# Filling the attention stacks from SBUF, and weighing two key tiles side by side

**Profile.** One profiled execution on the slowest core, in us unless ns is written; L12 is line 12 of the kernel. 1 busy time (PEld: TensorE's weight loads), 2 busy tenths in 40 slices (PEclk: granted clock), 3 DMA queues, 4 the chain that ended last, 5 costly groups with the idle time before them and its releaser, 6 DMA issues.

```text
span 330.1 us, 6315 instructions; the slowest of 8 cores (326.2 to 330.1 us)
## 1 busy us (share of the span) xinstructions
PE 308.3 (93%) x2502; PEld 223.1 (68%) x2502; DVE 214.5 (65%) x423; ACT 186.4 (56%) x343; POOL 70.0 (21%) x73
## 2 busy tenths in 40 slices
PE   8979799999999999998999999999999999989980
PEld 4868778989989988977854444444444445668970
DVE  4674836235256775893279888888888873665576
ACT  1537869369568077146204777777777777433440
POOL 2131200820950134144300000000000000020462
PEclk9998979999999999999999999999999999997996
DMA  7920054000001000029640122111211100000001
GB/s 171 305 69 1 4 222 127 2 0 0 2 0 34 0 0 3 1 74 317 197 131 2 38 69 57 39 39 52 58 39 38 38 3 0 2 0 2 0 3 64
DMA packets 15584, 18.16 MB, mean 55 GB/s; under 512 B 1857, under 2 KB 12993, under 8 KB 15554
## 3 DMA queue, kind: packets, MB, share of 16 engines
q1 hardware_dynamic: 15552, 17.75, 17.9%
q10 hardware_dynamic: 2, 0.00, 0.0%
HBM read 12.47 MB, written 5.24 MB: 54 GB/s over the span
## 4 chain that ended last, share of the span: by engine, by line
PE 80%; DVE 11%; ACT 4%; issue 3%; POOL 2%; DVEq 0%; POOLq 0%; ACTq 0%
PE banks L105 13%; PE banks L107 13%; PE banks L106 13%; PE banks L1334 11%; PE banks L1306 9%; PE banks L1323 8%; PE banks L1240 4%; PE banks L1189 2%; DVE maxima L891 2%; ACT f L521 2%; DVE x_in L99 1%; POOL vh L488 1%; PE banks L1343 1%; PE banks L1195 1%; PE banks L1088 1%
## 5 line engine op out<-in xcount | busy, mean ns | idle before, releaser
L654 ACT ACTIVATE probs<-banks 128x512 f32<-128x512 f32 x128 | 75.9, 597 | 46.4 <-PE banks L1323 42.4
L891 DVE TENSOR_REDUCE maxima<-banks 128x1 f32<-128x1024 f32 x64 | 77.9, 1223 | 21.7 <-PE banks L1306 19.9
L1323 PE MATMUL banks<-q_stack,k_stack 98*128 98x512 bf16 x128 | 48.5, 384 | 0.4 <-ACT probs L654 0.4
L1334 PE MATMUL banks<-probs,vh 128*32 128x128 f32 x1024 | 41.2, 279 | 0.0
L1334 PEld LDWEIGHTS banks<-probs,vh 128*32 128x32 f32 x1024 | 24.1, 109 | 24.7 <-issue 14.3
L1306 PE MATMUL banks<-k_stack,q_stack 96*128 96x512 bf16 x128 | 38.4, 381 | 1.9 <-DVE maxima L891 0.7
L714 DVE TENSOR_TENSOR wide_lo<-f,wide_hi 128x512 fp32r<-128x512 f32 x32 | 24.1, 759 | 22.6 <-ACT wide_hi L514 22.6
L488 POOL COPY vh<-rows_v 128x128 f32<-128x128 f32 x16 | 4.7, 296 | 107.1 <-PE banks L1334 107.1
L1240 PE MATMUL banks<-wqk_hi 128*128 128x512 f32 x95 | 26.1, 413 | 0.0
L521 ACT ACTIVATE f<-banks,columns 128x512 f32<-128x512 f32 x20 | 13.9, 697 | 19.6 <-PE banks L107 15.2
L1323 PEld LDWEIGHTS banks<-q_stack,k_stack 98*128 98x128 bf16 x128 | 13.1, 103 | 17.1 <-issue 8.8
(11 more groups left out here) (217 smaller groups left out, 690.2 us busy)
## 6 DMA issues: line engine op xcount, KB each, us to landing
k_stack<-k_rows SPq DMA_DIRECT2D x16, 192.0 KB, 2.6
k_rows<-k_parts SPq DMA_DIRECT2D x4, 384.0 KB, 3.3
q_stack<-q_rows SPq DMA_DIRECT2D x16, 96.0 KB, 2.0
x_in<-in_x SPq DMA_DIRECT2D x4, 256.0 KB, 5.3
w_raw<-in_W2T SPq DMA_DIRECT2D x1, 1024.0 KB, 9.2
w_raw<-in_W3T SPq DMA_DIRECT2D x1, 1024.0 KB, 11.5
xT_raw<-in_U SPq DMA_DIRECT2D x1, 1024.0 KB, 8.3
qk<-in_U SPq DMA_DIRECT2D x1, 1024.0 KB, 5.5
```

The lines of the kernel that those rows point to most:

```text
L654: act.activation(probs[:, n % (2 * T), :], banks[:, ST + n % 2, :], ACT.Exp).then_inc(exp_done, 1)
L891: dve.tensor_reduce(maxima[:, j % 2, q:q + 1], banks[:, 2 * ((step - 1) % 2):2 * ((step - 1) % 2) + 2, :], AX.XY, ALU.max).then_inc(max_re ...
L1323: pe.matmul(banks[:, ST + n % 2, :], k_stack[0:rows, slot, P * kt:P * kt + P], q_stack[0:rows, slot, :], start=True, stop=True).then_inc(s ...
L1334: mm = pe.matmul(banks[VW * u:VW * u + VW, PV + j % 2, 0:QUARTER], vh[:, j % 2, kt, :], probs[:, (T * j + kt) % (2 * T), QUARTER * u:QUART ...
```

**Starting point.**

| | us |
|---|---|
| median of 3 runs | 331.78 (331.61 to 331.97) |
| the profiled execution, its own time | 331.86 |
| its span on the slowest core (others from 326.2) | 330.1 |
| TensorE busy | 308.3 (93%) |
| VectorE busy | 214.5 (65%) |
| ScalarE busy | 186.4 (56%) |
| share of the chain that ended last: TensorE | 80% |
| stretch 190 to 260 (heads only): TensorE / VectorE / ScalarE busy of 70.00 | 68.97 / 59.00 / 51.44 |

**Computes.**

```python
xn = layer_norm(x, g1, b1)
q = (xn @ Wq).reshape(B, S, H, dk).transpose(0, 2, 1, 3)     # H = 16, dk = 16, S = 1024
k = (xn @ Wk).reshape(B, S, H, dk).transpose(0, 2, 1, 3)
v = (xn @ Wv).reshape(B, S, H, dk).transpose(0, 2, 1, 3)
scores = jnp.einsum('bhqd,bhkd->bhqk', q, k) / np.sqrt(dk)
attn = jax.nn.softmax(scores, axis=-1)
o = jnp.einsum('bhqk,bhkd->bhqd', attn, v)
o = o.transpose(0, 2, 1, 3).reshape(B, S, D) @ Wo
```

**Change tried.** The stacks in SBUF are filled from the parts in SBUF, with three loads for q (each part broadcast to the 3, 2 or 1 places it takes) and three for k; there are no rows in DRAM. FILL_LOADS goes from 38 to 12. For all heads but the last two, the values of two key tiles are weighed at once: column groups 0 and 1 take the even tile with 256 queries each, groups 2 and 3 the odd tile. Even and odd tiles are added when the head is transposed, now by two products with a matrix of two identities (128 x 64, made by GpSimd) instead of one transpose.

```diff
+        fold_ident = sb("fold_ident", [P, 2 * VW])
...
-                                          ("o_out", [P, 2, QUARTER], F32)])
+                                          ("o_out", [P, 2, 2 * QUARTER], F32)])
...
-        q_dram = nc.dram_tensor("q_rows", [D, NPOS, HALF], BF16).ap()
-        k_dram = nc.dram_tensor("k_rows", [D, NPOS, S], BF16).ap()
...
 
         def last_out(n, t):
             return banks[:, LAST_BANK[n][t], 0:D]
+        def weighed_columns(j):
+            return slice(0, 2 * QUARTER if j < NH - DIRECT else QUARTER)
+
+        def turned_head(j):
+            first = weighed_columns(j).stop
+            return banks[:, PV + j % 2, first:first + P]
+
         HEAD0 = 2 * TH + 1
 
         def step_base(j):
...
 
         @block.sync
         def _(sp):
-            def store_unit(n):
-
-                which, m, c, _ = UNITS[n]
-                own = unit_parts(n)
-                sources = ((own, own[:, 0:2, :], own[:, 0:1, :]) if which else
-                           (own[:, 0:1, :].to_broadcast([P, 3, HALF]), own[:, 1:2, :].to_broadcast([P, 2, HALF]),
-                            own[:, 2:3, :]))
-                sp.wait_ge(part3_done, n + 1)
-                for first, many, src in zip((0, 3, 5), (3, 2, 1), sources):
-                    sp.dma_start((q_dram, k_dram)[which][P * m:P * m + P, first:first + many,
-                                                         HALF * c:HALF * c + HALF], src).then_inc(unit_stored[n], 16)
-
-            def load_stack(stack, rows, sems, j):
-                sp.dma_start(stack[0:STACK, j % SLOTS, :], rows[DK * j:DK * j + DK, :, :]
-                             .rearrange("r a s -> (r a) s")).then_inc(sems[j % SLOTS], 16)
+            def load_keys(j):
+                m, row, to = j // (NH // K), DK * (j % (NH // K)), 0
+                for many in range(PARTS, 0, -1):
+                    sp.dma_start(k_stack[to:to + DK * many, j % SLOTS, :],
+                                 k_parts[row:row + DK, PARTS * m:PARTS * m + many, :]).then_inc(k_loaded[j % SLOTS], 16)
+                    to += DK * many
+
+            def load_queries(j):
+                m, row, to = j // (NH // K), DK * (j % (NH // K)), 0
+                for n in range(PARTS):
+                    many, part = PARTS - n, PARTS * m + n
+                    sp.dma_start(q_stack[to:to + DK * many, j % SLOTS, :],
+                                 q_parts[row:row + DK, part:part + 1, :].to_broadcast([DK, many, HALF]))\
+                        .then_inc(q_loaded[j % SLOTS], 16)
+                    to += DK * many
 
             def load_shift(j):
 
...
             sp.wait_ge(tile_ready, CUT_H1[1] + K)
             load_weights(sp, "Uo")
 
-            for n in range(EARLY_UNITS):
-                store_unit(n)
-            sp.wait_ge(unit_stored[2], 3 * 16)
             sp.wait_ge(tile_ready, CUT_A)
+            sp.wait_ge(part3_done, 3)
             for j in range(SLOTS):
-                load_stack(q_stack, q_dram, q_loaded, j)
-            store_unit(4)
-            for n in (0, 4):
-                sp.wait_ge(unit_stored[n], 3 * 16)
+                load_queries(j)
+            sp.wait_ge(part3_done, 5)
             for j in range(SLOTS):
-                load_stack(k_stack, k_dram, k_loaded, j)
-                if j == 1:
-                    store_unit(5)
-            for n in (1, 3, 5):
-                sp.wait_ge(unit_stored[n], 3 * 16)
+                load_keys(j)
+            sp.wait_ge(part3_done, len(UNITS))
             load_shift(0)
             for j in range(NH):
                 if j == SLOTS:
...
                     load_shift(j + 1)
                 if j + SLOTS < NH:
                     sp.wait_ge(st_ready, T * (j + 1))
-                    load_stack(q_stack, q_dram, q_loaded, j + SLOTS)
-                    load_stack(k_stack, k_dram, k_loaded, j + SLOTS)
+                    load_queries(j + SLOTS)
+                    load_keys(j + SLOTS)
             for t in range(TH):
                 sp.wait_ge(out_done, t + 1)
                 sp.dma_start(outb[:, t, :], y_rows[:, t, :]).then_inc(out_stored, 16)
...
             pool.affine_select(out=ident[:, :], in_=ident[:, :], compare_op=ALU.not_equal, fill=1.0, base=0,
                                pattern=[[-1, P]], channel_multiplier=1).then_inc(ident_ready, 1)
             pool.memset(ones_line[:, :], 1.0).then_inc(ident_ready, 1)
+            pool.wait_ge(ident_ready, 1)
+            pool.tensor_tensor(fold_ident[:, :], ident[:, 0:2 * VW], ident[:, 2 * VW:P], ALU.add).then_inc(prepared, 1)
             for g in range(PAIRS):
                 ln_in.roots(pool, g)
             for part, value in zip(v, (1.0, 0.0)):
...
                 act.wait_ge(pv_done, 4 * (j + 1))
                 if j >= 2:
                     act.wait_ge(o_turned, j - 1)
-                act.activation(o_out[:, j % 2, :], banks[:, PV + j % 2, 0:QUARTER], ACT.Copy).then_inc(o_copied, 1)
+                columns_of = weighed_columns(j)
+                act.activation(o_out[:, j % 2, columns_of], banks[:, PV + j % 2, columns_of], ACT.Copy).then_inc(o_copied, 1)
 
             def attention_hi(k):
                 act.wait_ge(aoT_ready, k + 1)
...
 
             def divide_head(j):
 
-                turned = banks[:, PV + j % 2, QUARTER:QUARTER + P].rearrange("p (u r) -> p u r", u=TH)
+                turned = turned_head(j).rearrange("p (u r) -> p u r", u=TH)
                 dve.wait_ge(o_turned, j + 1)
                 dve.reciprocal(inv_sum[:, j % 2, :], turned[:, :, DK]).then_inc(inv_done, 1)
                 if j >= NH - DIRECT:
...
             mlp_out(0, range(TH))
             hidden_2(1)
 
-            FILL_ROWS, FILL_LOADS, FILL_MAXIMA, FILL_TAIL = (8, 3), 38, 3, (14, 3, 5)
+            FILL_ROWS, FILL_LOADS, FILL_MAXIMA, FILL_TAIL = (8, 3), 12, 3, (14, 3, 5)
 
             def fill(bank, many):
 
...
 
                 slot = j % SLOTS
                 if q == 0:
-                    pe.wait_ge(q_loaded[slot], 16 * (j // SLOTS + 1))
-                    pe.wait_ge(k_loaded[slot], 16 * (j // SLOTS + 1))
+                    pe.wait_ge(q_loaded[slot], 16 * PARTS * (j // SLOTS + 1))
+                    pe.wait_ge(k_loaded[slot], 16 * PARTS * (j // SLOTS + 1))
                 if step <= 2:
                     pe.wait_ge((av_copied, rest_done)[step - 1], (T // 2, len(UNITS))[step - 1])
                 else:
...
 
             def weigh_values(j, kt):
 
-                pe.wait_ge(exp_done, T * j + kt + 1)
+                pe.wait_ge(exp_done, T * j + kt + 2)
                 if kt == 0:
                     pe.wait_ge(vh_ready, j + 1)
                     if j >= 2:
                         pe.wait_ge(o_divided, j - 1)
-                for u in range(4):
-                    mm = pe.matmul(banks[VW * u:VW * u + VW, PV + j % 2, 0:QUARTER], vh[:, j % 2, kt, :],
-                                   probs[:, (T * j + kt) % (2 * T), QUARTER * u:QUARTER * u + QUARTER],
-                                   start=kt == 0, stop=kt == T - 1)
-                if kt % 2 == 1:
-                    mm.then_inc(pv_done, 1)
+                if j >= NH - DIRECT:
+                    for n in (kt, kt + 1):
+                        for u in range(TH):
+                            mm = pe.matmul(banks[VW * u:VW * u + VW, PV + j % 2, 0:QUARTER], vh[:, j % 2, n, :],
+                                           probs[:, (T * j + n) % (2 * T), QUARTER * u:QUARTER * u + QUARTER],
+                                           start=n == 0, stop=n == T - 1)
+                else:
+                    for u in range(TH):
+                        n, half = kt + u // 2, 2 * QUARTER * (u % 2)
+                        mm = pe.matmul(banks[VW * u:VW * u + VW, PV + j % 2, 0:2 * QUARTER], vh[:, j % 2, n, :],
+                                       probs[:, (T * j + n) % (2 * T), half:half + 2 * QUARTER],
+                                       start=kt == 0, stop=kt == T - 2)
+                mm.then_inc(pv_done, 1)
 
             def transpose_head(j):
 
                 pe.wait_ge(o_copied, j + 1)
-                pe.transpose(banks[:, PV + j % 2, QUARTER:QUARTER + P], o_out[:, j % 2, :], ident[:, :])\
-                    .then_inc(o_turned, 1)
+                if j >= NH - DIRECT:
+                    pe.transpose(turned_head(j), o_out[:, j % 2, 0:P], ident[:, :]).then_inc(o_turned, 1)
+                    return
+                by_block = turned_head(j).rearrange("p (h b r) -> p b h r", h=2, b=2)
+                for b in range(2):
+                    mm = pe.matmul(by_block[:, b, :, :], o_out[:, j % 2, P * b:P * b + P],
+                                   fold_ident[:, :].rearrange("p (h r) -> p h r", h=2), start=True, stop=True)
+                mm.then_inc(o_turned, 1)
 
             def last_head(n):
 
...
                     pe.wait_ge(wo_added, K + 1)
                     pe.wait_ge(inv_done, NH - 1)
                 for u in range(TH):
```

(14 more changed lines are left out.)

**Predicted.** TensorE was taken to set the period in the loop, and DMA to hold up the hand-over. The sum 331.8 - 5.4 + 0 = 326.4 us was put at 326.0, as halved products may give more; range 321.5 to 329.5.

**Outcome.** The kernel needs nearly the same time, 0.39% more.

| | before | after |
|---|---|---|
| median, us | 331.61 (9 runs, lowest 330.28) | 332.88 (9 runs, lowest 331.86) |
| ratio to before, 95% interval | 1 | 1.0039 (1.0023 to 1.0055) |
| from the first fill to the first maximum tile, us | 8.6 on all cores | 3.6 to 4.9 by core |
| from the first maximum tile to the last transpose, us | 119.8 on all cores | 124.9 to 125.1 |
| a head in the loop, us | 6.73 | 7.04 |

The kernel became slower by 0.4%, 1.3 us (0.8 to 1.8). In some executions one die of the chip or both ran at a lower granted clock and took longer (one of after took 353.93 us), and all ratios and intervals here leave these out. The profiled execution of after took 331.86 us, the fastest of its nine, as long as the profiled one of before; the page is of core 3, with a span of 330.1 us.

What follows compares the result with a forecast made beforehand.

Steps and rivals of the forecast that it cites:

- What bounds the kernel: In the loop over heads, TensorE was said to set the period; a head took 6.7 us.
- The hand-over: Before the second block's attention, key loads issued at about 157.0 bring the first tile earlier: 4.9 to 5.9 us gained.
- The weighing: In each head, half the products with doubled columns: 0.03 to 0.05 us less per two key tiles, 0.16 a head.
- The fold: At each head's end, one 0.16 us transpose becomes four half-wide records of about 0.3 us in all, 0.15 more.
- Over 14 heads the two cancel: In the loop, 0.16 us a head gained by weighing offsets 0.15 more for turning the head: net 0.
- Six DMA issues a head: In the loop, six issues instead of two still fit, even at 0.8 us each: 4.8 of a head's 6.7 us.
- would come close to late: In the DMA queue, the shift rows behind a head's six issues would come close to late; no time was added.
- The strongest way to a slower kernel: In 14 heads, four records at 0.16 us each, weighing gaining nothing: 6.7 us lost, 4.9 gained, 333.6 us; slower had 0.06.

**Why the prediction was wrong.**

The prediction was 326.0 us with a range of 321.5 to 329.5; the kernel takes 332.9 and is slower than before. The main cause is the fold: turning a head by two f32 products with a matrix of two identities takes 0.49 us of TensorE where one transpose took 0.16, and with almost nothing given back by the weighing, each of 14 heads became 0.31 us longer, 4.3 us in all (4.1 by the length of the whole loop). With one transpose in place of the fold, which leaves half of a head's result out, and all else kept, a head took 6.71 us instead of 7.04, and the kernel 329.2 us.

- **What bounds the kernel.** TensorE sets the period of a head; right. In the middle of the loop of after (190 to 260) TensorE is busy for 68.02 of 70.00 us, VectorE and ScalarE for 56.60 and 49.39, and the period moved by what TensorE's own records moved.
- **The hand-over, forecast at 4.9 to 5.9 us gained, 5.4 taken.** Right in kind, too large for most cores. Measured from the first fill to the first maximum tile it is 3.8 to 5.1 us by core, and 5.1 on the slowest core of the profile, whose wait behind the fills was the shortest of the eight. The forecast let the key loads start when their unit is finished, and gave a load 0.4 to 0.5 us of the queue. A load takes 0.62 us, and the twelve query loads, which were left out of the sum, still held the queue for 0.6 to 1.7 us after the unit was done. With only two heads' query loads ahead of the key loads, the tile stood 3.0 us behind the first fill on all cores.
- **The weighing, forecast at 0.16 us gained a head.** It gave next to nothing: 0.57 us for two key tiles against 0.58, 0.04 us a head. That the column work stays was right. The expected gain for eight instructions fewer was not there, so neither their number nor the number of weight loads set the time.
- **The fold, forecast at 0.3 us.** The forecast was that one transpose of 0.16 us becomes four records half as wide, 0.15 us more, and of this cost and the gain of the weighing it said "Over 14 heads the two cancel". This is the step that failed. The fold took 0.49 us, 0.33 more than the transpose, so this term was too small by 0.18 us a head, 2.5 us in all; the missing gain of the weighing makes another 1.7. That the records are half as wide saved nothing: each took 0.12 us (0.49 / 4). In the same trace sixteen float32 records of the gate, far behind the attention, with 128 columns of weights too, but with only 8 columns to stream, take 0.12 us each as well (1.94 / 16):

```profile
294.27 1.95 PE L1450 MATMUL banks<-wg,rest 128*128 128x8 f32 x16 [0.27 <-ACT rest L683]
296.21 0.47 PE L105 MATMUL banks<-oT_hi,xT_hi 128*128 128x512 f32 x1
```

So at these widths the streamed columns don't set the time. What the two have in common is a load of 128 columns of weights for every record. The records of the weight loads (PEld), of the fold in after and of the transpose in before:

```profile
211.88 0.52 PEld L1356 LDWEIGHTS banks<-fold_ident,o_out 128*128 128x128 f32 x4 [0.41 <-issue]
```

```profile
208.03 0.14 PEld L1343 LDWEIGHTS banks<-ident,o_out 128*128 128x128 f32 x1 [0.20 <-issue]
```

The four of the fold take 186 to 192 ns each, overlap, and cover about as much as the fold itself. The Trainium skill ("TensorE: Matmul & The Clock Gate", LDWEIGHTS (loading the stationary operand)) gives a weight load its number of columns divided by 1.2 in ns, whatever its rows, so an estimated 107 ns for 128 columns and 0.43 us for four. The trace's distance of 0.12 us a record is near that, the length of its load records is not. That the weight loads are the limit, and not some other cost of a record, is therefore likely but not shown: no run changed the weights' columns alone.

- **Six DMA issues a head.** That six a head instead of two fit was right: with the loads from SBUF and the weighing and transpose of before, the period stayed at 6.72 us. That the shift rows (the two rows of a stack that subtract the maximum), which stand behind these loads in the queue, "would come close to late" was right too, but the sum had no term for the head in which four more loads stand ahead of them. It costs one wait of 1.0 to 1.2 us in after, and 1.3 to 1.6 with the shorter heads of that other kernel. With these four loads issued behind the shift rows no such wait was left, and the loop shrank by 1.1 us.
- **The strongest way to a slower kernel** named this cause: a fold of four records at 0.16 us each with nothing gained by weighing, 0.48 more a head, and 333.6 us. The records cost 0.12 us each, 0.33 more a head, and the time came within 0.7 us of it; but part of that is luck, as this way had the fold dearer than it is and no wait for shift rows. The range ended at 329.5 all the same, and slower had a chance of 0.06.

The sum as measured: -3.8 to -5.1 at the hand-over and +5.1 to +5.3 in the loop (4.1 for the heads, 1.0 to 1.2 for the wait), so 0.0 to +1.5, against a measured +1.3 (0.8 to 1.8). In the profiled execution the slowest core had the hand-over's full 5.1, and it took as long as the one of before, 331.86 us. In four other kernels that have the same hand-over, the slowest core of the profile took 4.2 to 4.6 us from the first fill to the tile, so it gained 4.1 to 4.5, which makes +0.6 to +1.2. That the other executions of after are of this kind is argued; only one was profiled.

The two halves, measured by themselves, gave -2.4 us (-3.7 to -1.2; the loads from SBUF with the old weighing, 329.3) and +4.9 us (+4.0 to +5.9; the new weighing and fold with the rows in DRAM, 336.6). They add up to +2.5 where the whole is +1.3, a difference that their intervals cover.

**What to carry to other kernels.**

Half as many matmuls with twice the columns were worth next to nothing here, 0.57 us against 0.58: compare the distance between starts with the column work before paying for the reordering. What pays for it, here a reduction folded into a transpose, is to be priced by its records and not by their width: each float32 product was two records, and each record with 128 columns of weights took 0.12 us with 64 columns to stream and with 8. Measure the parts of a change apart as well: the loads from SBUF alone made this kernel 0.7% faster, and the fold took that back and more. And where one queue issues everything, write down who stands behind whom: loads that nobody needs soon belong behind the small transfer that the next head waits for, and the first loads of head 0 ahead of those of heads 2 and 3.
